# First layer with its powers ahead of the margins and its splits behind the last results; attention's end with scaled margins among the slots and dummy products in TensorE's pauses

### What does this kernel compute?

```python
x = x + 0.5 * ffn(layernorm(x))      # first layer: 8 experts, top 1
x = x + attn(layernorm(x))           # per-token linear attention, 16 heads
x = x + 0.5 * ffn(layernorm(x))      # second layer, same weights
...
# ffn: logits = xf @ wg; top1 = argmax; rank = position among the tokens of that expert
#      slot = top1 * capacity + rank   (capacity 641; later tokens are dropped)
#      h = gelu(buf[e] @ W1[e] + b1[e]); y = h @ W2[e] + b2[e]    (256 -> 1024 -> 256)
#      out = y[slot] * softmax(logits)[top1]
# attn: q, k = exp(-0.5 * (x @ W + b)**2); v = x @ Wv + bv
#       out = (sum over a head of q * k) * v @ Wo + bo
```

### What was edited?

In the first layer GpSimd does the power of expert 0's second group before all its margins, and gathers the margins of expert 1 in two halves between results 1, 2 and 3 of expert 0. VectorE takes the statistics of expert 1's first group before the loop, those of each next expert's second group ahead of result 1 (GpSimd does its power ahead of scatter 1), and the last results ahead of the weights, the split of W1 and the split of attention's matrices. Expert 2's W2 goes to the buffer that experts 0 and 1 use. At the end of attention the scaled margins of the last group stand between two of its slot steps, its row weights ahead of its place steps, and 22 dummy matmuls are put in four places.

```diff
     def pair(i, head):
         yield Turn(ffn, i, 0), Turn(ffn, i, 1), Turn(ffn, i + 1, 0), head
-        yield Turn(ffn, i, 1), Turn(ffn, i + 1, 0), Turn(ffn, i + 1, 1), False
+        yield Turn(ffn, i, 1), Turn(ffn, i + 1, 0), Turn(ffn, i + 1, 1), 2 * head
...
     # DMA queue
                     weights1(Turn(0, 1, 0))
-                    sp.wait_ge(p_lo, 1)
-                    weights2(Turn(0, 1, 0))
+                    weights2(Turn(0, 1, 0), w2_first)
                     biases(Turn(0, 1, 0))
                     weights1(Turn(0, 1, 1))
+                    sp.wait_ge(p_lo, 1)
                     weights2(Turn(0, 1, 1))
...
     # GpSimd
+                    slots_rstd(0, 1)
                     pool.wait_ge(s_lg, 16 * PN)
-                    for j in range(GA):
-                        gather_margins(0, j)
-                    slots_rstd(0, 1)
-                    for j in range(GA, ST):
+                    for j in range(ST):
                         gather_margins(0, j)
                     slots_rstd(1, 0)
                     for j in range(GA, ST):
                         gather(0, 1, j)
-                    for j in range(ST // 2):
-                        gather_margins(1, j)
                     pool.wait_ge(s_copy, 16 * C)
...
                         e, p = y // NY % E, y % NY
-                        if ffn == 0 and p == GA and e + 1 < E:
+                        if ffn == 0 and p == 1 and e + 1 < E:
                             slots_rstd(e + 1, 1)
-                            if e == 0:
-                                for j in range(ST // 2, ST):
-                                    gather_margins(1, j)
+                        if ffn == 0 and e == 0 and p in (2, 3):
+                            for j in range((p - 2) * ST // 2, (p - 1) * ST // 2):
+                                gather_margins(1, j)
...
     # VectorE, first layer
                     for k in range(KD):
                         w2_lo(first, k, w2_first)
+                    slots_stats(Turn(0, 0, 1), 0)
...
                         second(dve, count, hidden, x, range(0, 2))
                         slots_margins(x, e_lg)
-                        slots_stats(y, 0)
                         second(dve, count, hidden, x, range(2, 4))
                         slots_weights(x)
...
                     slots_lo(y, 0)
                     if not ahead:
                         w1_lo(y, 1)
+                    if ffn == 0:
+                        slots_stats(y, 1)
                     result(x, 1)
                     second(dve, count, hidden, x, range(6, 8))
                     if ffn == 0:
-                        slots_stats(y, 1)
                         hidden(y, 0, range(0, 3))
                         slots_z(y, 1, ffn)
...
                     hidden(y, 0, range(6, 8))
+                    result_tail(x, count, SURE)
                     if ffn == 0:
                         slots_weights(y)
                         if z:
                             for k in range(KD):
                                 w1_lo(z, k)
...
                         q.then_inc(p_lo, 1)
-                    result_tail(x, count, SURE)
...
     # VectorE, attention's end
-                slots(g4)
+                for i in range(3):
+                    slot(g4, i)
                 pick(g4, 5)
-                place(g4, 0)
+                for i in range(3, SLOT):
+                    slot(g4, i)
                 pick(g4, 6)
                 pick(g4, 7)
-                place(g4, 1)
-                place(g4, 2)
+                for i in range(PLACE):
+                    place(g4, i)
...
     # TensorE, attention's end
                 values(T - 1)
+                warm_up(4, 0)
                 counts(g3)
                 transpose_o(U - 2)
+                warm_up(4, 0)
                 project(T - 4)
                 transpose_o(U - 1)
                 project(T - 3)
                 slot_rows(g3)
                 project(T - 2)
                 project(T - 1)
+                warm_up(6, 0)
                 counts(g4)
+                warm_up(8, 0)
                 slot_rows(g4)
```

More of the change, by code:

```diff
@@ L91, in pair @@
         yield Turn(ffn, i, 0), Turn(ffn, i, 1), Turn(ffn, i + 1, 0), head
-        yield Turn(ffn, i, 1), Turn(ffn, i + 1, 0), Turn(ffn, i + 1, 1), False
+        yield Turn(ffn, i, 1), Turn(ffn, i + 1, 0), Turn(ffn, i + 1, 1), 2 * head
     if ffn == 0:
-        yield from pair(0, True)
+        yield from pair(0, 1)
     with engine.Fori(1 - ffn, E // 2 - 1) as i:
-        yield from pair(i, False)
+        yield from pair(i, 0)
     i = E // 2 - 1
-    yield Turn(ffn, i, 0), Turn(ffn, i, 1), None, False
-    yield Turn(ffn, i, 1), Turn(ffn + 1, 0, 0), None, False
+    yield Turn(ffn, i, 0), Turn(ffn, i, 1), None, 0
+    yield Turn(ffn, i, 1), Turn(ffn + 1, 0, 0), None, 0
 def tile_at(ffn, e, p):
@@ L679, in _ @@
                         continue
-                    ahead = ffn == 0 and not head
+                    ahead = ffn == 0 and head != 1
                     if not last and not ahead:
@@ L683, in _ @@
                     second(act, count, gelu, x, range(0, 4))
-                    if head:
+                    if head == 1:
                         slots_tanh(x)
@@ L1200, in _ @@
                         w2_lo(y, 1, staged)
-                        slots_margins(y, e_lg if head else None)
+                        slots_margins(y, e_lg if head == 1 else None)
                     else:
```

### What did one profiled run look like?

The page is one execution under the profiler, slowest core; times in us unless marked ns, Lnnn a source line. Parts: engine busy times, 40 slices in busy tenths (PEclk is TensorE's granted clock), DMA queues, the critical chain, the costliest instruction groups (busy, mean ns, idle before and its releaser), DMA issues.

```text
span 654.6 us, 14869 instructions
## 1 busy us (share of the span) xinstructions
PE 603.6 (92%) x4615; PEld 577.4 (88%) x4616; DVE 462.4 (71%) x1229; ACT 400.6 (61%) x890; POOL 292.8 (45%) x299
## 2 busy tenths in 40 slices
PE   9979699899999899988999998689999999999993
PEld 9868699889989899968998987479999999999993
DVE  3867686878778797847788877448586686676841
ACT  0147465657657667645877775277568767577740
POOL 2074845456554753342342423342445765445222
PEclk9997989999999999998999999799999999999998
DMA  8369315235153341237012122333343442433000
GB/s 322 130 231 295 111 35 173 100 110 169 50 163 109 118 139 56 83 95 253 32 60 89 50 102 99 134 121 99 104 128 104 156 150 69 165 107 104 27 19 17
DMA packets 39624, 76.54 MB, mean 117 GB/s; under 512 B 13956, under 2 KB 28428, under 8 KB 34944
## 3 DMA queue, kind: packets, MB, share of 16 engines
q1 hardware_dynamic: 30464, 59.00, 27.5%
q0 software_dynamic: 9088, 16.66, 8.1%
HBM read 61.20 MB, written 23.72 MB: 130 GB/s over the span
## 4 chain that ended last, share of the span: by engine, by line
PE 69%; DVE 14%; issue 7%; POOL 3%; DMA 3%; ACT 2%; DVEq 0%; ACTq 0%; POOLq 0%; SPq 0%
PE bank L1371 20%; PE bank L1372 20%; PE bank L1373 20%; PE bank L1376 4%; PE bank L1386 2%; DVE stats L955 2%; DVE lo_part L1014 1%; ACT xe L607 1%; DVE xe L998 1%; POOL xe L478 1%; PE bank L1484 1%; POOL xe L486 1%; DVE w1l L934 1%; DMA xe<-lgt,row_idx 1%; POOL xe L496 1%
## 5 line engine op out<-in xcount | busy, mean ns | idle before, releaser
L607 ACT ACTIVATE xe<-bank,b1s 128x256 f32<-128x256 f32 (+1 forms) x256 | 126.8, 495 | 96.1 <-PE bank L1373 91.6
L1371 PE MATMUL bank<-w2h,hi_part 128*128 128x256 f32 (+1 forms) x584 | 166.4, 285 | 5.6 <-DVE xe L1035 3.4
L1372 PE MATMUL bank<-w2l,hi_part 128*128 128x256 f32 (+1 forms) x584 | 165.2, 283 | 0.0
L1373 PE MATMUL bank<-w2h,lo_part 128*128 128x256 f32 (+1 forms) x584 | 164.8, 282 | 0.0
L1014 DVE TENSOR_TENSOR lo_part<-xe,hi_part 128x256 fp32r<-128x256 f32 (+1 forms) x256 | 109.4, 452 | 77.6 <-ACT hi_part L613 75.9
L1371 PE MATMUL bank<-zth,w1h 128*128 128x256 f32 (+1 forms) x512 | 154.4, 302 | 4.2 <-DVE ztl L1005 4.1
L1373 PE MATMUL bank<-zth,w1l 128*128 128x256 f32 (+1 forms) x512 | 153.4, 300 | 0.0
L1372 PE MATMUL bank<-ztl,w1h 128*128 128x256 f32 (+1 forms) x512 | 152.8, 298 | 0.0
L613 ACT CAST hi_part<-xe 128x256 fp32r<-128x256 f32 (+1 forms) x256 | 110.4, 431 | 12.0 <-ACT xe L607 1.9
L1371 PEld LDWEIGHTS bank<-w2h,hi_part 128*128 128x128 f32 (+1 forms) x584 | 109.1, 187 | 7.3 <-issue 2.8
L1373 PEld LDWEIGHTS bank<-w2h,lo_part 128*128 128x128 f32 (+1 forms) x584 | 108.8, 186 | 0.5
(11 more groups left out here) (181 smaller groups left out, 1098.1 us busy)
## 6 DMA issues: line engine op xcount, KB each, us to landing
raw<-w SPq DMA_DIRECT2D x30, 1024.0 KB
xe<-x_t SPq DMA_DIRECT2D x16, 256.0 KB, 4.9
xl<-x SPq DMA_DIRECT2D x4, 1024.0 KB, 8.7
out<-xe SPq DMA_DIRECT2D x8, 512.0 KB, 2.9
xe<-xl SPq DMA_DIRECT2D x7, 512.0 KB, 7.1
xg<-xe SPq DMA_DIRECT2D x3, 1072.0 KB, 5.1
xe<-b SPq DMA_DIRECT2D x16, 128.0 KB, 3.1
arena<-w SPq DMA_DIRECT2D x2, 1024.0 KB
```

The source lines that it names most:

```text
L607: s_.activation(h, bank[2 + i % 4][:, 0:c1 - c0], ACT.Gelu, bias=b1s[:, x.b, f:f + 1]).then_inc(e_g, 1)
L1371: t_.matmul(o, ah, bh, start=first, stop=False)
L1372: t_.matmul(o, ah, bl, start=False, stop=False)
L1373: return t_.matmul(o, al, bh, start=False, stop=last)
```

### How long did it take before?

| | |
|---|---|
| time, median of 3 (lowest, highest) | 657.14 us (655.52, 657.23) |
| profiled execution, its span | 656.32 us, 654.6 us |
| mean granted TensorE clock | 0.975 |
| TensorE busy | 603.6 us (92%) |
| VectorE busy | 462.4 us (71%) |
| ScalarE busy | 400.6 us (61%) |
| GpSimd busy | 292.8 us (45%) |
| chain that ended last | TensorE 69%, VectorE 14%, issue 7%, GpSimd 3%, DMA 3% |

### What did the forecast say?

The prediction took TensorE to bound the kernel, so only its pauses and slower clock could be won. Its terms, 3 + 4.5 + 1.5 = 9 us, gave 648 us, taken as 648.5 us, range 642.5 to 654 us.

### What happened to the run time?

The edit saved 1.0% of the run time.

The changed kernel takes 649.8 us (median of 4 runs, 648.27 to 652.12) against 656.93 us (655.52 to 657.23) beside it: a ratio of 0.9899, with a 95% interval of 0.9859 to 0.9938, or 7.1 us less. The profiled execution took 651.25 us, with a span of 649.5 us, so that it shows 5.1 us of the gain.

The account below looks back on a forecast made before the run.

Parts of the forecast that it names:

- the first layer's head: Start of the first layer, where VectorE's scaling waits 2.33 and 4.72 us for powers; 3 us to be won as a whole.
- other turns: First layer's later turns: TensorE's 4.9 us of waits for scaling and 2.0 us for results; 4.5 us to be won.
- attention's end: Last stretch of attention: dummy products keep the clock, row weights come about 0.4 us earlier; 1.5 us to be won.
- the last results passing the splits: First layer's other turns: last results go ahead of the splits, against TensorE's 2.0 us of waits for results.
- expert 1's margins, gathered behind scatter 2: First layer's head: they land near 87 us, VectorE stalls, and most of the gain of this stretch is given back.
- the 1.5 us for the first power: First layer's head: the first power moves ahead of the margins, which wins about 1.5 us.

### Why the prediction held for the whole and missed in its parts

The prediction was 648.5 us, in a range of 642.5 to 654 us; the kernel took 649.8 us. Its sum of 9 us was made of 3 us in the first layer's head, 4.5 us in its other turns and 1.5 us at attention's end. Only the second of these held to the end of the kernel, so that the time came within 1.3 us of the forecast is in part luck.

The main cause of the gain is that the statistics and the power of the next expert's second group come earlier in each turn of the first layer. With that alone the kernel took 651.4 us, 5.6 us under the 656.96 us of before, and the turns after the head 167.57 instead of 171.94 us. VectorE's 2.4 us of statistics moved into a stretch where it waited for a product of TensorE or a copy of ScalarE (0.61 and 1.65 us in the turn from 104 us of the kernel before), and no transposes of TensorE wait for a scaling in these turns any more; before there were eight such waits of 4.9 us.

*The other turns, 4.5 us forecast.* The mechanism held: the turns won 4.4 us by that move alone and 4.2 us in the changed kernel with its last results put back. The changed kernel's own turns won 2.9 us, or 4.6 us if the 1.7 us of slow clock behind the head's last pause (an estimate from 0.86, 0.50 and 0.79 in the three stretches of 2 us from 101.25 us) are counted to the head. The step that failed is that the last results passing the splits would add to it by removing waits of 2.0 us: the waits went, but the turns became no shorter by it. They took 167.72 us with the results put back, and with the results early 169.02 us in the changed kernel and 167.90 us in the kernel whose early gathers of margins (below) take the head's pause away. What took the gain back stands at expert 5, in the rows of ScalarE and TensorE of the changed kernel:

```profile
182.88 0.47 ACT L603 ACTIVATE xe<-bank,b1s 128x256 f32<-128x256 f32 x1 [5.05 <-issue]
...
187.24 0.76 PE L1375 MATMUL bank<-ident,xe 128*128 128x128 f32 x4 [1.88 <-DVE xe L994]
```

With the results early, TensorE reaches expert 5 ahead of its scaling, waits 1.88 us at 187 us, and then runs 3.5 us at a granted clock of 0.51. The scaling stands behind four low parts on VectorE, these wait for ScalarE, and ScalarE stood 5.05 us ahead of 182.88 us with no releaser in the profile. It stands 3.9 to 5.1 us there in all six traces; why is not shown. With the results late TensorE waits 1.12 us at 187 us, for a result, reaches the scaling when it is done, and the clock stays at 1.00. So the early results pay in the first turn only: with them put back the kernel took 652.17 us, 2.4 us more, as TensorE stood 7.44 us for one result behind margins and splits.

*The head, 3 us forecast, 2.4 us in the changed trace, and 0.7 us with the slow clock behind its last pause.* The step that expert 1's margins, gathered behind scatter 2, would land near 87 us and stall VectorE was right: they were used at 87.36 us after a wait of 6.07 us. That this wait gives the head's gain back was shown by taking it away: with these gathers in an earlier pause of GpSimd the kernel took 645.09 us, 4.7 us under the changed one, and the head 58.63 instead of 63.47 us. GpSimd works its gathers off in program order, and the gather that ended the wait was issued at 85.33 us. The Trainium skill, Perfetto Trace Analysis, section DMA Instruction — SWDGE (GPSIMD), says that the end which the profile shows for such an instruction is that of the descriptors and not of the data; the trace agrees, since that gather ends at 86.28 us and VectorE goes on at 87.36 us. The step that failed is the 1.5 us for the first power, counted as kept. The scaling behind it came 2.05 us earlier (0.39 us of that from an earlier start), but all six gathers of expert 0's margins now stand behind the power; they were used at 61.34 instead of 59.71 us, VectorE waited 3.91 us for them, and the next scaling came at 63.66 instead of 63.34 us: nothing was left of it. The three traces with the old order wait 0.80 to 3.05 us for these margins, the three with the new one 3.13 to 4.21 us.

*Attention's end, 1.5 us forecast, 1.65 us measured.* The sum had the right size: the dummies alone won 1.0 us there, which leaves the rest to the order of slots and row weights. What failed is the step from there to the end of the kernel: the second layer took 1.0 us longer in the changed trace, 1.2 us longer with the dummies alone. In all four traces with the dummies it took 230.4 to 232.1 us and had a stretch of 3 us or more at a clock of 0.50 to 0.56 in its first 15 us; in both traces without them it took 229.3 to 229.4 us and had none. The dummies keep the clock through the last projections. Without them it then fell in the warm-up matmuls alone (0.50), where TensorE waits for gathers; with the dummies alone it fell there less (0.78) and again in real products, and over the second layer TensorE was busy 217.63 instead of 216.12 us. So the dummies won nothing for the whole that the one run shows: 656.86 us with them alone, against 656.96 us (655.54 to 658.99 us). The order of the slots was not tried by itself. The Trainium skill, TensorE: Matmul & The Clock Gate, Part 1 (The HAM clock gate), states that the clock is held back by default and released by activity, and that how many matmuls run slow differs between runs of one kernel. The trace agrees with the first half, with 0.53 in the first stretch after the pause at 412 us; no run here shows the second half, as each kernel has one trace.

What stays open is why the changed trace loses 1.2 us between the first layer and attention's last groups. These are the stretches that begin 20 us behind the end of the turns, first of the changed kernel and then of the kernel before:

```profile
290.27:294.27 4.00, 2.76 (x7) 2.18 (x8) 3.67 (x16) 1.14 (x3) 1.41 (x2) 0.52 1.06 354
294.27:298.27 4.00, 4.00 (x20) 3.82 (x19) 1.46 (x8) 1.99 (x5) 0.73 (x1) 0.63 1.11 385
...
295.96:299.96 4.00, 2.91 (x11) 2.52 (x12) 3.67 (x17) 1.93 (x4) 1.49 (x3) 0.76 1.09 356
299.96:303.96 4.00, 4.00 (x24) 3.73 (x23) 2.69 (x10) 2.33 (x6) 0.64 (x1) 0.81 1.11 380
```

The clock falls there in all six traces. By what it lacks to 1.00, an estimate, 3.4 us were lost in the changed trace and 1.7 us in each of the others, which is enough for the 1.2 us; why the slow stretch is longer in this trace was not shown. The kernel with expert 1's margins gathered early has the same code from there on and lost nothing (125.53 us against 126.07 us before and 127.31 us in the changed trace). The four times of the changed kernel spread over 3.9 us (648.27 to 652.12 us); that such slow stretches make the spread was not shown either. What the early load of expert 2's W2 does was not tried by itself; the turns won as much in the kernel without it.

### What carries over to other kernels?

Before a wait is taken away, write down what the waiting engine does next in program order and when that will be ready: here two scalings came 2.1 and 3.7 us earlier, and the margins behind them took most of both gains back. Once the gathers of the second margins were moved into a pause of the issuing queue, the kernel won 4.7 us more. The safest home for work that must come earlier is a stretch in which its engine waits for another one; that paid in the turns after the first, while a reordering without such a stretch only exchanged one wait for another. Dummy products that keep TensorE's clock are worth what the next real stretch gains less what the fall costs where it lands later: read the granted clock on for some 20 us behind them. And when stages are compared by borders, read the clock just behind each border: a pause in one stage can be paid for in the next, as with the 1.7 us here.

### What did the runs show that was not expected?

The clock can fall behind a short pause: after a wait of 1.88 us in the changed kernel it stood at 0.51 for 3.5 us, and in the kernel with expert 1's margins gathered early, after nearly the same wait (1.86 us), at 0.57 over the four microseconds from 182 us; after waits of 0.9 to 1.3 us at this place in the kernel before, the one with the powers alone and the one with the last results put back it stayed at 1.00. The slow stretch cost about as much as the pause (3.5 us at 0.51 are 1.7 us lost). And one new order can be worth nothing in the later turns and 2 us in the first, with the slow clock behind its pause counted in. The early last results are such an order, because only the first turn has margins to wait for and attention's splits to do.
